# Routing work spread between two batches, first job loads moved ahead of a weight load, diagonals and routing weights moved on GpSimd

## What was changed

- The routing on DVE is cut into pieces: the largest logit is found ahead of batch 0's first rotation, the second choice after batch 0 is weighed, the ranks (three products on PE, now in the bank that held the logits, and copied to SBUF) between the rotations of batch 1, and the slots after batch 0's low half. PE no longer waits for the slots ahead of the first attention mix, and ten matmuls that kept it busy there are gone.
- SP loads the rows of jobs 0 and 1 ahead of the second expert's down weights.
- The weights of the two results are worked out on POOL (with pow in place of ACT's exp and DVE's reciprocal) after expert 1 is split, and the diagonals in two halves after experts 5 and 6, instead of after expert 7.
- The list of jobs is made after batch 2 in place of batch 0.

```diff
+DIAGONALS_AFTER = {5: range(0, NT // 2), 6: range(NT // 2, NT)}
...
             sp.wait_ge(s_first_lo, FIRST_GU)
             sp.dma_start(st_gu[:, :, :], w_gu[:, 1, :, :]).then_inc(s_stgu1, 16)
+            sp.wait_ge(s_scat, 16 * TOPK * NT)
+            for j in range(2):
+                load(j, j % 2)
             sp.wait_ge(s_first_lo, FIRST_PARTS)
             sp.dma_start(st_dn, w_dn[:, 1, :, :]).then_inc(s_stdn1, 16)
-
-            sp.wait_ge(s_scat, 16 * TOPK * NT)
-            for j in range(4):
+            for j in range(2, 4):
                 load(j, j % 2)
...
+            def diagonals(tiles):
+
+                pool.wait_ge(s_wts, 2)
+                for t in tiles:
+                    for c in range(TOPK):
+                        ins = pool.tensor_scalar(diag[:, t, c, :], ident, wts[:, c, t:t + 1], None, ALU.mult)
+                ins.then_inc(s_diag, 1)
+
+            def weights():
+
+
+                m2, larger, ahead, more, ex = (rt[:, n, :] for n in (2, 4, 5, 6, 7))
+                pool.wait_ge(s_ahead, 1)
+                link(pool.tensor_tensor(ex, base_e[:, 0:1].broadcast_to([P, NT]), m2, ALU.pow))
+                link(pool.tensor_scalar(larger, ex, 1.0, None, ALU.add))
+                link(pool.tensor_tensor(larger, larger, minus1[:, 0:1].broadcast_to([P, NT]), ALU.pow))
+                link(pool.tensor_tensor(ex, ex, larger, ALU.mult))
+
+                link(pool.tensor_tensor(more, larger, ex, ALU.subtract))
+                link(pool.tensor_tensor(more, more, ahead, ALU.mult))
+                pool.tensor_tensor(wts[:, 0, :], ex, more, ALU.add).then_inc(s_wts, 1)
+                pool.tensor_tensor(wts[:, 1, :], larger, more, ALU.subtract).then_inc(s_wts, 1)
...
                 if e in ADD_AFTER:
                     add_input(ADD_AFTER[e])
+                if e == 1:
+                    weights()
+                if e in DIAGONALS_AFTER:
+                    diagonals(DIAGONALS_AFTER[e])
...
-            pool.wait_ge(s_wts, 1)
-            for t in range(NT):
-                for c in range(TOPK):
-                    ins = pool.tensor_scalar(diag[:, t, c, :], ident, wts[:, c, t:t + 1], None, ALU.mult)
-            ins.then_inc(s_diag, 1)
...
-            act.wait_ge(s_second, 1)
-            act.activation(ex[:, :], rt[:, 2, :], ACT.Exp).then_inc(s_exp, 1)
-
-            act.activation(unused[:, :], ones[:, 0:1], ACT.Sqrt)
-
...
             def mix(b, w):
                 past(pe, s_amix, b)
-                if b == 0:
-
-                    pe.wait_ge(s_slots, 1)
...
+            def rank():
+
+
+                pe.wait_ge(s_pick, 1)
+                pe.wait_ge(s_cst, 16)
+                pe.matmul(bank[7][:, 0:ET], upper, both[:, :], start=True, stop=False)
+                pe.matmul(bank[7][:, 0:ET], ones[:, :], cum[:, :], start=False, stop=True)
+                pe.matmul(bank[7][:, ET:ET + E], ones[:, :],
+                          cum[:, :].rearrange("p (e t) -> p e t", e=E)[:, :, NT - 1],
+                          start=True, stop=True).then_inc(s_pos, 1)
+
             pe.wait_ge(s_wl, 1)
             project(0, 0)
             project(0, 1)
-
-
-            pe.wait_ge(s_pick, 1)
...
-            keep_warm(bank[5][:, 0:P], 10)
...
-            pe.wait_ge(s_ol, 1)
             for b in range(B - 1):
                 project(b + 1, 0)
                 mix(b, b % 2)
+                if b == 0:
+                    rank()
                 project(b + 1, 1)
+                if b == 0:
+                    pe.wait_ge(s_ol, 1)
+
+                    pe.wait_ge(s_ranks, 1)
                 project_out(b)
...
+            route_largest()
             rotate(0, 0, 0)
...
+            low_out_weights()
             rotate(0, 0, 1)
             weigh(0, 0)
+            route_second()
...
             for b in range(B):
                 if b + 1 < B:
                     rotate(b + 1, (b + 1) % 2, 0)
+                if b == 0:
+                    ranks_out()
                 low_mixed(b)
                 if b + 1 < B:
+                    if b == 0:
+                        slots()
                     rotate(b + 1, (b + 1) % 2, 1)
                     weigh(b + 1, (b + 1) % 2)
-                if b == 0:
+                if b == 2:
                     jobs()
-                if b == 1:
-                    weights_of_ranks()
-                if b == 2:
-                    weights_ahead()
-                if b == 3:
-                    weights()
+                    dve.tensor_tensor(ahead, i1, i2, ALU.is_gt).then_inc(s_ahead, 1)
```

More of the change, by code:

```diff
@@ L2 @@
+import math
 from contextlib import ExitStack
@@ L121, in moe_mix_kernel @@
         cum = sb("cum", [P, ET])
-        ex = sb("ex", [P, NT])
+        base_e = sb("base_e", [P, 1])
+        minus1 = sb("minus1", [P, 1])
         slot = sb("slot", [P, ET])
+        ranks = sb("ranks", [P, ET + E])
         rt = sb("rt", [P, 8, NT])
@@ L224, in moe_mix_kernel @@
         s_h = sem("s_h"); s_xn = sem("s_xn"); s_xn_act = sem("s_xn_act"); s_hTp = sem("s_hTp"); s_hTh = sem("s_hTh"); s_hTl = sem("s_hTl")
-        s_logit = sem("s_logit"); s_lT = sem("s_lT"); s_rows = sem("s_rows"); s_pick = sem("s_pick"); s_pos = sem("s_pos")
-        s_second = sem("s_second"); s_exp = sem("s_exp"); s_slots = sem("s_slots"); s_jobs = sem("s_jobs"); s_wts = sem("s_wts")
+        s_logit = sem("s_logit"); s_lT = sem("s_lT"); s_rows = sem("s_rows"); s_pick = sem("s_pick"); s_pos = sem("s_pos"); s_ranks = sem("s_ranks")
+        s_base = sem("s_base"); s_ahead = sem("s_ahead"); s_slots = sem("s_slots"); s_jobs = sem("s_jobs"); s_wts = sem("s_wts")
         s_qkv = sem("s_qkv"); s_rot = sem("s_rot"); s_right = sem("s_right"); s_rope = sem("s_rope"); s_kn = sem("s_kn")
@@ L335, in _ @@
             pool.memset(inv_d[:, :], 1.0 / D).then_inc(s_fill, 1)
+            pool.memset(base_e[:, :], math.e)
+            pool.memset(minus1[:, :], -1.0).then_inc(s_base, 1)
+            pool.wait_ge(s_base, 1)
             def normalise(n):
@@ L629, in gates @@
                 act.activation(gate[:, k % GATES, :], bank[k][:, :], ACT.Silu).then_inc(s_g, 1)
-            act.wait_ge(s_diag, 1)
+            act.wait_ge(s_ready, E)
             for k in range(NT // 2):
@@ L882, in _ @@
             pe.wait_ge(s_sum, B)
-            pe.wait_ge(s_diag, 1)
+            pe.wait_ge(s_diag, len(DIAGONALS_AFTER))
             for t in range(NT):
@@ L977, in _ @@
             te = lambda a: a.rearrange("p (e t) -> p t e", e=E)
-            top, i1, m2, i2, larger, ahead, more = (rt[:, n, :] for n in range(7))
+            top, i1, m2, i2 = (rt[:, n, :] for n in range(4))
+            ahead = rt[:, 5, :]
             rev = cst[:, C_REV:C_REV + ET]
-            dve.wait_ge(s_rows, B // 2)
-            link(dve.tensor_tensor(et(lgs[:, :]), bank[7][:, 0:ET].rearrange("p (t e) -> p e t", e=E),
-                                   bc(dev2[:, :], NT), ALU.mult))
@@ L984, in _ @@
[L984 to L1003, removed]
+            def route_largest():
+                dve.wait_ge(s_rows, B // 2)
+                link(dve.tensor_tensor(et(lgs[:, :]), bank[7][:, 0:ET].rearrange("p (t e) -> p e t", e=E),
+                                       bc(dev2[:, :], NT), ALU.mult))
+                link(dve.tensor_reduce(top, te(lgs[:, :]), AX_X, ALU.max))
+                link(dve.tensor_tensor(et(gap[:, :]), et(lgs[:, :]), bc(top, NT), ALU.subtract))
+                dve.wait_ge(s_cst, 16)
+                link(dve.scalar_tensor_tensor(tmp[:, :], gap[:, :], 0.0, rev, ALU.is_equal, ALU.mult))
+                link(dve.tensor_reduce(i1, te(tmp[:, :]), AX_X, ALU.max))
+                link(dve.tensor_tensor(et(first[:, :]), et(rev), bc(i1, NT), ALU.is_equal))
@@ new lines, in route_second @@
+            def route_second():
+                link(dve.scalar_tensor_tensor(slot[:, :], first[:, :], -3e38, gap[:, :], ALU.mult, ALU.add))
+                link(dve.tensor_reduce(m2, te(slot[:, :]), AX_X, ALU.max))
+                link(dve.tensor_tensor(et(tmp[:, :]), et(slot[:, :]), bc(m2, NT), ALU.is_equal))
+                link(dve.tensor_tensor(tmp[:, :], tmp[:, :], rev, ALU.mult))
+                link(dve.tensor_reduce(i2, te(tmp[:, :]), AX_X, ALU.max))
+                link(dve.tensor_tensor(et(second[:, :]), et(rev), bc(i2, NT), ALU.is_equal))
+                link(dve.tensor_tensor(both[:, :], first[:, :], second[:, :], ALU.add))
+                dve.tensor_tensor_scan(cum[:, :], cst[:, C_CONT:C_CONT + ET], both[:, :], 0.0, ALU.mult, ALU.add
+                                       ).then_inc(s_pick, 1)
@@ new lines, in low_out_weights, with ranks_out, slots @@
+            def low_out_weights():
+                dve.wait_ge(s_oh, 1)
+                dve.wait_ge(s_wout, 16)
+                dve.tensor_tensor(wout_l[:, :, :], wout, wout_h[:, :, :].bitcast(F32), ALU.subtract).then_inc(s_ol, 1)
+            def ranks_out():
+                dve.wait_ge(s_pos, 1)
```

(17 more changed lines are left out.)

## The computation

```python
x = L0_attn_X                                # (8, 256, 256), so 2048 tokens of 256
xn = _layernorm(x)
# attention part
h = layernorm(xn, ln_w, ln_b)
Q, K, V = split(h @ W_in + b_in, 3)
Q, K = rope_half(Q), rope_half(K)
A = sum(cos_sim(K) * V, axis=-2)             # one row for each batch
s = (A[:, None, :] * Q) @ W_out + b_out + xn
# expert part: 8 experts, inner width 512, each token goes to its top 2
top_v, top_i = top_k(softmax(xn @ gate_weight.T), 2)
top_v = top_v / top_v.sum(-1)
for e in range(8):
    gate, up = split(xn @ gate_up_proj[e].T, 2)
    out += combine_w[:, e] * ((silu(gate) * up) @ down_proj[e].T)
result = x + s * silu(out)
```

## Baseline

| what | us |
|---|---|
| median of the timed runs | 331.14 |
| profiled execution, its own time | 331.03 |
| its span in the trace | 328.2 |
| PE busy, POOL busy | 301.1, 217.5 |
| DVE busy, ACT busy | 147.7, 130.8 |
| the 32 scatters on POOL, first start to last end | 43.19 to 84.71 |
| last attention product ahead of the first job ends | 93.67 |
| mean granted PE clock 93 to 100 us, 100 to 108 us | 0.70, 0.63 |
| the same 108 to 296 us | 1.00 |
| last down product of the 39 jobs ends | 298.6 |
| last gather of y_hi starts | 319.43 |

### Profiler output for the unedited kernel

How to read it: one execution, slowest core, us unless ns; L and a number is a source line. 1 busy time by engine, 2 the same in 40 slices (tenths; PEclk the granted TensorE clock), 3 DMA queues, 4 the chain that set the end, 5 groups by cost and what they waited for, 6 DMA issues and landing times.

```text
span 328.2 us, 6606 instructions
## 1 busy us (share of the span) xinstructions
PE 301.1 (92%) x1800; PEld 257.9 (79%) x1801; DVE 147.7 (45%) x351; ACT 130.8 (40%) x308; POOL 217.5 (66%) x193
## 2 busy tenths in 40 slices
PE   8797969999948999999999999999999999997864
PEld 8464859889937789888988988988988988986531
DVE  2777967877741333333233243243343333320435
ACT  3765235666524243343334334334334324331211
POOL 2970057777239902994999978809809999777770
PEclk9999999999985999999999999999999999999965
DMA  6999012322522521271271562551552222345474
GB/s 197 367 384 340 9 64 96 110 101 98 176 69 75 196 64 48 58 245 48 60 243 48 176 174 71 178 184 56 182 177 64 71 89 64 111 125 133 130 219 130
DMA packets 27662, 44.57 MB, mean 136 GB/s; under 512 B 3329, under 2 KB 22657, under 8 KB 26626
## 3 DMA queue, kind: packets, MB, share of 16 engines
q1 hardware_dynamic: 22274, 24.49, 22.7%
q0 software_dynamic: 5376, 19.93, 19.4%
HBM read 27.89 MB, written 16.52 MB: 135 GB/s over the span
## 4 chain that ended last, share of the span: by engine, by line
PE 68%; POOL 9%; DVE 9%; issue 6%; ACT 3%; DMA 3%; POOLq 1%; SPq 0%; ACTq 0%
PE bank L798 30%; PE bank L818 14%; PE bank L729 7%; POOL hT L434 4%; PE bank L807 4%; PE bank L760 3%; POOL hT L440 3%; PE bank L769 2%; PE bank L742 2%; POOL xn L427 2%; PE bank L890 2%; DMA hT<-rows,slots_i 1%; PE bank L748 1%; DMA xs<-in_x 1%; DVE bns L904 1%
## 5 line engine op out<-in xcount | busy, mean ns | idle before, releaser
L798 PE MATMUL bank<-gu_h,parts_j 128*128 x312 | 102.6, 411 | 0.0
L798 PEld LDWEIGHTS bank<-gu_h,parts_j 128*128 128x128 f32 x312 | 56.6, 192 | 11.0
L798 PE MATMUL bank<-gu_l,parts_j 128*128 x156 | 62.2, 399 | 0.0
L818 PE MATMUL bank<-dn_h,parts_j 128*128 x312 | 57.3, 280 | 1.6 <-DVE parts_j L1137 1.6
L368 POOL TENSOR_TENSOR gu_h<-st_gu,ones 128x2048 fp32r<-128x2048 f32 x7 | 25.2, 3596 | 50.4 <-PE bank L818 39.5
L1137 DVE TENSOR_TENSOR parts_j<-bank,parts_j 128x512 fp32r<-128x512 f32 x39 | 27.0, 691 | 69.7 <-ACT parts_j L600 69.7
L818 PEld LDWEIGHTS bank<-dn_h,parts_j 128*128 128x128 f32 x312 | 50.7, 188 | 5.3 <-issue 1.8
L357 POOL DMA_INDIRECT rows<-xn,slots_i x32 | 32.1, 1003 | 30.2 <-DVE slots_i L1065 20.8
L1132 DVE TENSOR_TENSOR work_j<-bank,work_j 128x512 f32<-128x512 f32 x39 | 27.0, 691 | 54.1 <-PE bank L798 54.1
L605 ACT ACTIVATE work_j<-bank 128x256 f32<-128x256 f32 x39 | 14.9, 383 | 87.3 <-PE bank L818 87.3
L818 PE MATMUL bank<-dn_l,parts_j 128*128 x156 | 44.2, 283 | 0.0
(11 more groups left out here) (150 smaller groups left out, 490.8 us busy)
## 6 DMA issues: line engine op xcount, KB each, us to landing
st_gu<-in_w_gu POOLq DMA_DIRECT2D x6, 1024.0 KB, 5.2
rows<-parts_j SPq DMA_DIRECT2D x1, 4992.0 KB, 22.0
work_j<-rows SPq DMA_DIRECT2D x39, 128.0 KB, 2.1
rows<-work_j SPq DMA_DIRECT2D x39, 128.0 KB, 1.7
work_j<-in_w_dn POOLq DMA_DIRECT2D x6, 512.0 KB, 4.4
st_gu<-in_w_gu SPq DMA_DIRECT2D x2, 1024.0 KB, 14.7
work_a<-in_x POOLq DMA_DIRECT2D x4, 512.0 KB, 5.0
result<-xs SPq DMA_DIRECT2D x8, 256.0 KB, 2.5
```

The source lines that it names most:

```text
L798: ins = pe.matmul(bank[2 * up + u][:, :], a[:, u, k, :], c, start=(n == 0), stop=(n == 3 * KD - 1))
L818: ins = pe.matmul(bank[6][:, 0:D], a[:, u, c, :], b_, start=(n == 0), stop=(n == 3 * KI - 1))
```

## Expected

The prediction took PE's 5.84 us wait ahead of the jobs and POOL's 18.59 us of diagonals holding up the gathers as bounds; front and end, limited by PE's chain, gave 331.1 - 11 = 320 us, range 315.5 to 325.

## Measured

New time over old: 0.9486, so faster.

| kernel | us, median (range, runs) | the kernel before beside it | ratio, 95% interval |
|---|---|---|---|
| the changed kernel | 313.71 (313.42 to 315.39, 4) | 331.16 | 0.9486 [0.9437, 0.9534] |
| the same kernel, measured once more | 317.45 (315.32 to 318.25, 4) | 331.83 | 0.9558 [0.9489, 0.9628] |

The change makes the kernel faster by 17.4 us in the measurement that answers the prediction, and by 14.4 us in a second one. Ratios and their intervals are taken over part of the executions only, so they differ a little from the quotient of the medians.

What follows compares the result with a forecast made beforehand.

Steps and rivals of the forecast that it cites:

- the front: Ahead of the jobs: job 0's rows arrive 4 us earlier, perhaps 1 us of low clock returns, jobs shift 4 to 5 us.
- Slots later, first scatter at about 49.4 us: Routing on DVE: eleven steps now follow batch 0's mix, so the first scatter moves from 43.19 to about 49.4 us.
- Job 0's rows ready at 95.5 us, 4 us earlier: SP's load of job 0's rows, no longer behind weights: they arrive near 95.5 us instead of 99.52.
- Attention wins at most 1 us: PE's attention keeps its 7.0 us a batch and gains at most 1 us.
- Perhaps 1 us of the low clock comes back.: PE around the first job, where the clock was 0.63: perhaps 1 us of the loss is regained.
- The jobs shift by 4 to 5 us: The whole job stage on PE moves 4 to 5 us earlier.
- The diagonals fit in POOL's holes: Half of the diagonals costs 9.3 us and fits POOL's idle time, 9.20 us ahead of expert 7's split.
- The end: gathers free 6 to 10.5 us earlier, PE's own chain the limit: Gathers of y_lo wait for expert 6's last store, 6 to 10.5 us earlier; PE's chain allows about 10.5 us overall.
- The way to the other side: Slower case: scatters collide with the weight load, half diagonals delay the last splits; about 335 us, chance of over 1% slower 0.03.

## Review

### Why the prediction was right or wrong

The main cause of the measured 17.4 us is that two waits went, one ahead of the jobs and one behind them. The loads of the first job's rows moved ahead of a weight transfer for which SP's queue had stood 13.7 us, so that PE's idle time there fell from 5.84 to 0.87 us; and 18.59 us of diagonals moved off the path between the last weight split and the gathers. Of the 16.5 us between the profiled spans, 5.0 are the wait ahead of the jobs, 7.0 the end behind them, 2.0 job 0's clock, 1.6 the pace of the down products and 0.85 attention. With the loads put back alone the kernel took 322.56 us, with the diagonals put back alone 323.08 us, against 313.71 and 317.45 us in two measurements of the whole change and 331.2 to 331.9 us before. In the traces the loads put back cost 7.4 us between attention's end and job 1, and the diagonals put back 6.7 us behind the jobs.

The prediction said 320 us, with 315.5 to 325 as its range. The direction and both mechanisms were right; the size of the front was not. The second measurement, 317.45 us, lies inside the range, but its profiled execution was 3.2 us longer up to job 1, with the granted clock at 0.78 and 0.79 in parts of attention and at 0.74 around job 0, where the first had 1.00; the prediction had no term for that. The jobs behind that and the end took as long as in the first.

- **Slots later, first scatter at about 49.4 us.** Right: 48.84 us. The later scatters cost at most the 0.87 us that PE still waits for job 0's rows, whose load goes out at 91.69 us, once the scatters have landed.
- **Job 0's rows ready at 95.5 us, 4 us earlier.** Too late by 1.8: they were turned at 93.69 us, 5.83 us earlier. The last scatter ended at 90.22 us and not near 91, and from there its landing and the load took 3.5 us and not 4.5 (the load went out at 91.69 us and took 2.0).
- **Attention wins at most 1 us.** Right in this execution: 0.85 us; in that of the second measurement attention ended 0.84 us later than before. PE's hole of 2.70 us in batch 0 did not go but was split into holes of 1.26 and 2.35 us.
- **"Perhaps 1 us of the low clock comes back."** Mis-sized, and this was readable: the kernel before showed a clock of 0.70 and 0.63 over 15 us around the first job. The stretch from the first turn to job 1 fell from 10.65 to 8.64 us, so 2.0 us came back, and with the late loads in place, keeping PE busy in the wait alone shortened the jobs from 197.8 to 195.2 us, by 2.6. That the 2.0 us came back has a share of luck: in three of the five profiled executions in which the loads were early, the low clock stood at job 0 all the same.
- **The jobs shift by 4 to 5 us.** This is the step that failed: they ended 9.5 us earlier. Beyond the forecast 5 us lie the 1.8 us of the rows, 1.0 us of the clock, and 1.6 us that no term of the sum had: the down products of a job took 1.38 instead of 1.42 us, from the place of the tiles in SBUF. With the tiles placed as before, the 1.42 us were back.
- **The diagonals fit in POOL's holes.** Right: 9.3 us for each half in holes of 9.16 and 9.20, and the splits of experts 6 and 7 held up no job.
- **The end: gathers free 6 to 10.5 us earlier, PE's own chain the limit.** Right. The gathers start 29.3 us ahead of the jobs' end instead of 19.2, 10 us more, of which the span gets 7.0, because PE's 14.2 us of products and DVE's 1.33 us for each pair then bound it. The prediction's sum had 6 to 6.5 us here. With all diagonals back behind the last weight split and the jobs ending at 289.3 us as in the changed kernel, the span was 6.7 us longer.
- **The way to the other side** (splits delayed, loads colliding with the weight transfer) did not happen; the weight split of expert 7 started at 238.34 us, right behind the second half of the diagonals and with the job stage never waiting.

The range was drawn around one number for the clock and one for the rows. With 9.5 and 7.0 us in place of 4.5 and 6.5 the sum gives 314.6 us, and the last 0.9 us lie outside the profiled spans.

### What to carry to other kernels

A wait just ahead of a dense stage on PE can cost more than its length: read the granted clock of the stretch behind it, count the records per us there against a stretch at full clock, and put the difference (2.0 to 2.6 us here) into the range and not only into the sum, as the clock can be low there without the wait. A queue issues in program order, so ask of each transfer what it waits for: a small load that PE needed next stood behind a large one that waited 13.7 us for a split, and belonged ahead of it. When two moves act on the two ends of a long stage, undo each alone: here each cost some 7 us again at its own end (7.4 and 6.7 us in the traces, of 16.5), and how much of the freed time gets through is set by the chain that bounds next.

### What the runs showed of the hardware

- The same program took 313.4 to 315.4 us in one measurement and 315.3 to 318.3 in another. The profiled execution of the second shows the low clock at places where the first shows 1.00, in this window view of the repeat:

```profile
44.00:50.00 6.00, 6.00 (x31) 5.09 (x30) 5.11 (x19) 1.33 (x4) 1.01 (x1) 0.79 0.01 3
50.00:56.00 6.00, 5.05 (x27) 4.22 (x26) 2.95 (x9) 3.69 (x12) 4.48 (x6) 0.78 0.28 98
...
98.00:104.00 6.00, 6.00 (x28) 5.11 (x29) 1.57 (x3) 1.67 (x5) 5.92 (x2) 0.74 0.23 87
```

  PE's largest holes between 39 and 52 us were of 1.26 and 2.35 us in the first and of 1.26 and 0.95 us in the second; the clock fell in the second only. The three executions at 313.4 to 313.9 us had a mean clock of 0.991, the one at 315.4 us 0.976, the four of the repeat 0.975. In the kernel before with early loads, and in the changed kernel with the old tile places, job 0 started at the low clock too; in the first profile of the changed kernel and with the diagonals put back it did not. Why one execution keeps the clock and another doesn't was not settled.
- The place of tiles in SBUF changed the pace of the down products, 55.6 against 57.3 us in the main group over 39 jobs, with the same instructions and the clock at 1.00. The gate and up products of a job showed no such step (2.80 us in the changed kernel, 2.79 and 2.81 before), nor did attention's projections (a mean of 345 ns for one product before and after).
- On POOL one tensor_tensor with pow on 128x16 values took 2.93 us, and the same form with a multiplication 0.22 us, as the changed kernel's timeline shows. It stood ahead of expert 2's split and delayed no job.

```profile
114.79 2.93 POOL L419 TENSOR_TENSOR rt<-base_e,rt 128x16 f32<-128x16 f32 x1
...
121.18 0.22 POOL L422 TENSOR_TENSOR rt<-rt 128x16 f32<-128x16 f32 x1
```
